# Relative-position attention with experts: the two clipped operand sets become one set with six more contraction rows

**Trace summary.** One profiled execution on the slowest core, in us unless ns is written; L12 is line 12 of the kernel. 1 busy time (PEld: TensorE's weight loads), 2 busy tenths in 40 slices (PEclk: granted clock), 3 DMA queues, 4 the chain that ended last, 5 costly groups with the idle time before them and its releaser, 6 DMA issues.

```text
span 570.9 us, 16039 instructions; the slowest of 8 cores (558.1 to 570.9 us)
## 1 busy us (share of the span) xinstructions
PE 451.4 (79%) x5846; PEld 349.0 (61%) x5846; DVE 350.8 (61%) x1061; ACT 291.5 (51%) x698; POOL 279.8 (49%) x419
## 2 busy tenths in 40 slices
PE   0799853538899997759899996689899999988376
PEld 0568621325577775547687874567788867666254
DVE  5788637737656776536667575456566675766343
ACT  1204315235655666327655664436655776767352
POOL 9111286826643565245454654144554645598320
PEclk9976856578988999779999999869999999999687
DMA  8068753668452445777653546675744344646952
GB/s 243 24 224 236 185 162 116 217 189 255 120 167 72 136 129 166 211 235 205 181 157 103 144 138 196 201 232 182 193 131 138 108 131 117 178 133 89 61 91 91
DMA packets 81548, 89.79 MB, mean 157 GB/s; under 512 B 7623, under 2 KB 62810, under 8 KB 81472
## 3 DMA queue, kind: packets, MB, share of 16 engines
q1 hardware_dynamic: 79936, 85.62, 50.8%
q0 software_dynamic: 1536, 3.15, 5.1%
HBM read 54.07 MB, written 35.72 MB: 157 GB/s over the span
## 4 chain that ended last, share of the span: by engine, by line
PE 43%; DMA 29%; SPq 12%; DVE 9%; issue 4%; ACT 3%; DVEq 0%; POOL 0%; POOLq 0%; ACTq 0%
DMA prow<-prob 15%; PE po L645 9%; SPq L347 7%; DMA skew<-qlin 7%; PE lg L589 5%; PE pk L558 4%; PE tpx L602 4%; PE aux L682 4%; PE tpy L618 4%; PE aux L690 4%; SPq L444 2%; PE tpy L602 2%; PE pk L544 2%; DMA qa<-opnd_a 1%; DMA xt<-in_x 1%
## 5 line engine op out<-in xcount | busy, mean ns | idle before, releaser
L925 ACT ACTIVATE probT<-tpx 128x512 f32<-128x512 f32 x128 | 77.2, 604 | 101.0 <-PE tpx L602 92.9
L1281 DVE TENSOR_REDUCE least<-lg 128x1 f32<-128x512 f32 x128 | 88.1, 688 | 53.8 <-PE lg L589 50.6
L974 POOL TENSOR_TENSOR unfolded<-band,consts 128x256 f32<-128x256 f32 x128 | 92.1, 733 | 31.8 <-DVE least L1316 22.6
L1312 DVE TENSOR_REDUCE least<-lg 128x1 f32<-128x256 f32 (+1 forms) x128 | 54.9, 429 | 61.5 <-PE lg L589 60.0
L937 ACT ACTIVATE prob<-lg,nmax 128x256 f32<-128x256 f32 x128 | 60.6, 473 | 41.8 <-DVE nmax L1320 31.8
L645 PE MATMUL po<-probT,vals 128*18 128x128 f32 (+1 forms) x2048 | 80.4, 290 | 0.7 <-POOL nearA L1032 0.5
L589 PE MATMUL lg<-kb,qb 96*128 96x384 bf16 (+2 forms) x224 | 65.3, 310 | 6.8 <-DMA kb<-opnd_b 6.8
L589 PE MATMUL lg<-ka,qa 96*128 96x128 bf16 (+5 forms) x288 | 69.7, 274 | 0.1
L1018 POOL TENSOR_SCALAR mfull<-nmax 128x4 f32<-128x4 f32 x32 | 8.4, 262 | 121.1 <-DVE nmax L1320 121.1
L618 PE MATMUL tpy<-consts,prob 128*128 128x128 f32 x256 | 57.1, 307 | 7.4 <-ACT probT L942 6.4
L645 PEld LDWEIGHTS po<-probT,vals 128*18 128x18 f32 (+1 forms) x2048 | 50.5, 102 | 14.8 <-issue 7.5
(11 more groups left out here) (188 smaller groups left out, 976.1 us busy)
## 6 DMA issues: line engine op xcount, KB each, us to landing
prow<-prob SPq DMA_DIRECT2D x96, 128.0 KB
band<-skew SPq DMA_DIRECT2D x16, 576.0 KB, 5.2
near<-prow SPq DMA_DIRECT2D x64, 128.0 KB
wi<-in_wi SPq DMA_DIRECT2D x16, 512.0 KB, 5.4
xn<-in_wo SPq DMA_DIRECT2D x16, 512.0 KB, 5.5
skew<-qlin SPq DMA_DIRECT2D x14, 512.0 KB, 7.3
prow<-prob SPq DMA_DIRECT2D x32, 96.0 KB
qb<-opnd_b SPq DMA_DIRECT2D x16, 96.0 KB
```

Source lines behind the costliest of these rows:

```text
L925: a.activation(places(NT // 2, NT), tpx[:], ACT.Exp, scale=-1.0).then_inc(tpx_read, 1)
L974: p.tensor_tensor(unfolded[:, n % NU], band[:, hd % NB, t:t + 2].rearrange("p s c -> p (s c)"), fmask[:], ALU.mult).then_inc(unfolded_read ...
L1281: v.tensor_reduce(found[:, 0:1], bank(far_bank(n)), AX.X, ALU.min).then_inc(far_least, 1)
L1312: v.tensor_reduce(found[:, 1:2], yb[:, end:], AX.X, ALU.min)
```

**Starting point.**

| | us |
|---|---|
| timed runs, median of 3 | 595.89 |
| timed runs, lowest and highest | 567.29 and 596.95 |
| the profiled execution, its own time | 572.73 |
| span of its slowest core (core 5), 16,039 instructions | 570.9 |
| spans of the other cores | 558.1 to 568.2 |

**Computes.**

```python
import jax, jax.numpy as jnp

def layernorm(x):                                   # eps 1e-5, no scale or shift
    return (x - x.mean(-1, keepdims=True)) / jnp.sqrt(x.var(-1, keepdims=True) + 1e-5)

def attention(x, Wq, Wk, Wv, Eq, Ek, Ev):           # x (8, 1024, 256), 16 heads of 16
    r = jnp.arange(1024)
    rel = jnp.clip(r[:, None] - r[None, :], -64, 64) + 64
    proj = lambda W: jnp.einsum('bsd,de->bse', x, W).reshape(8, 1024, 16, 16).transpose(0, 2, 1, 3)
    q, k, v = proj(Wq), proj(Wk), proj(Wv)
    a_q, a_k, a_v = Eq[rel], Ek[rel], Ev[rel]
    logits = (jnp.einsum('bhld,bhmd->bhlm', q, k) + jnp.einsum('bhld,lmd->bhlm', q, a_k)
              + jnp.einsum('bhmd,lmd->bhlm', k, a_q) + jnp.einsum('lmd,lmd->lm', a_q, a_k)) / 4.0
    attn = jax.nn.softmax(logits, axis=-1)
    out = jnp.einsum('bhlm,bhmd->bhld', attn, v) + jnp.einsum('bhlm,lmd->bhld', attn, a_v)
    return out.transpose(0, 2, 1, 3).reshape(8, 1024, 256)

def experts(x, w_router, wi, wo):                   # 8 groups of 1024 tokens, top 2 of 8 experts, capacity 128
    dispatch, combine = routing(x, w_router)        # rank of each token in its expert by a cumulative sum
    h = jax.nn.gelu(jnp.einsum('gech,ehf->gecf', jnp.einsum('gth,gtec->gech', x, dispatch), wi))
    return jnp.einsum('gech,gtec->gth', jnp.einsum('gecf,efh->gech', h, wo), combine)

def reference(x, Wq, Wk, Wv, Eq, Ek, Ev, w_router, wi, wo):
    xn = layernorm(x)
    return x + attention(xn, Wq, Wk, Wv, Eq, Ek, Ev) + experts(xn, w_router, wi, wo)
```

**Change tried.** Only one set of queries and keys is stored. What the other clipped side adds to a score is a number for each query, a number for each key, and a constant; two small matmuls make them for all heads (`base_sums`), they are split into three bf16 parts (`sums`) and read back as six more contraction rows: 105 rows in all, for both kinds of scores, where there were 96 and 99. Each head's keys stand twice side by side in `ka`, once with these rows filled and once with them cleared, so that every run of keys is one contiguous piece of one tensor. The reading of the first position chunks has three tiles at a time as before; in the steps it is two tiles a step instead of three. The operand loads of the later groups come one head every 8 steps, where they came in 8 steps running. Four of the eight value tiles, the third projection unit, the routing's softmax and choice, and the ranks move from the prologue into steps 0 to 8. The first group's skewed rows come into a buffer of their own and are added to the band by VectorE; the first key chunks are read by ScalarE and VectorE in turn. Layer normalisation goes by halves.

```diff
+KF = KX + 6
...
+SQ = S // 4
...
-NH0 = 3
...
-QL_PER_STEP, QL_FROM, RQ_FROM = 3, 1, 21
+QL_FIRST, QL_CHUNKS = 3, -(-ST // 3)
+QL_PER_STEP, QL_FROM, RQ_FROM = 2, 1, 21
 QL_STEPS = -(-ST // QL_PER_STEP)
-LOAD_LAG = (2, 2, 2, 1)
-RANKS_AT, ROWS_AT = 1, 3
-PARTS_AT = 4
+LOAD_LAG = 2
+ROUTE_AT, RANKS_AT, ROWS_AT, SCATTER_AT = 1, 5, 6, 7
+PARTS_AT, LOW_PART_AT, SUMS_AT = 2, 4, 5
+V_BEFORE = 4
+CLEAR_AT = 8
 RQ_W = 16
...
-PROJECT_AT, HIGH_AT, REST_AT, MIDDLE_AT, LOW_AT = 1, 3, 4, 5, 6
+PROJECT_AT, EVACUATE_AT, SUMS_LATE_AT = (0, 2), (1, 3), 5
...
-        ka, qa = sb("ka", [KX, 2, GH, S + 2 * PAD], BF16), sb("qa", [KX, 2, GH, S], BF16)
-        kb, qb = sb("kb", [KX, NH0, S], BF16), sb("qb", [KX, NH0, S], BF16)
+        ka, qa = sb("ka", [KF, 2, GH, 2 * S], BF16), sb("qa", [KF, 2, GH, S], BF16)
         vals = sb("vals", [P, H, NT, VW])
...
-                def load_b(hd):
-                    for dst, op in ((qb, OP_Q), (kb, OP_K)):
-                        load_slots(dst[:, hd % NH0], opnd_b, op, hd, b_in[hd % NH0])
...
+                def load_sums(op, hd, dst, done):
+                    half, r = divmod(hd, PAIR)
+                    first, n, row = (0, 2 * PARTS, r) if op == OP_Q else (PARTS, PARTS, PAIR + r)
+                    src = bass.AP(sums_d.tensor, ((half * P + row) * 2 * PARTS + first) * SQ, [[SQ, n], [CG * 2 * PARTS * SQ, QD], [1, SQ]])
+                    sp.dma_start(dst, src).then_inc(done, 16)
+                def load_q(g, j):
+                    hd = GH * g + j
+                    load_slots(qa[:, g % 2, j], opnd, OP_Q, hd, qa_in[g % 2][j])
+                    load_sums(OP_Q, hd, qa[ONES:ONES + 2 * PARTS, g % 2, j], qa_in[g % 2][j])
+                def load_k(g, j):
+                    hd = GH * g + j
+                    for version in range(2):
+                        load_slots(ka[:, g % 2, j, version * S:(version + 1) * S], opnd, OP_K, hd, ka_in[g % 2][j])
+                    load_sums(OP_K, hd, ka[KX + PARTS:KF, g % 2, j, 0:S], ka_in[g % 2][j])
+                def load_first(op, part, version=0, done=None):
+                    dst, slots = ((qa, Q_SLOTS), (ka, K_SLOTS))[op]
+                    for slot, of in enumerate(slots):
+                        if of == part:
+                            sp.dma_start(dst[slot * HD:(slot + 1) * HD, 0, :, version * S:(version + 1) * S],
+                                         opnd[op, part].rearrange("(h e) n -> e h n", e=HD)[:, 0:GH]).then_inc(done, 16)
+                def store_part(u, part):
+                    src, (_, op, h), ready = (hi, mid, lo)[part], units[u], (hi_ready, mid_ready, lo_ready)[part]
+                    sp.wait_ge(ready[u], 1)
+                    sp.dma_start(opnd[op, part, h * P:(h + 1) * P], src[:, op]).then_inc(part_out[op][part], 16)
...
+                    dst = band[:, hd % NB].rearrange("p s c -> p (s c)") if g else skewed_first[:, j]
+                    sp.dma_start(dst, src).then_inc(skew_in[j], 16)
...
-                def group_loads(g, n):
-                    order = [("q", 0), ("q", 1), ("q", 2), ("k", 0), ("k", 1), ("k", 2), ("q", 3), ("k", 3)]
...
+                    if g < NG and what < 2:
+                        if g == 2 and j == 0 and what == 0:
+                            for op in range(2):
+                                for part in range(PARTS):
+                                    sp.wait_ge(part_out[op][part], 32)
+                            sp.wait_ge(sums_out, 32)
                         ge(sp, tpy_done, NT * (GH * (g - 2) + j + 1))
                         ge(sp, rq_done, NCH * (g - 1))
-                        load_a(OP_Q if what == "q" else OP_K, g, j)
+                        (load_q, load_k)[what](g, j)
...
-                    if g + 1 < NG:
-                        group_loads(g + 1, at)
-                    if n % NT == 0 and n // NT + 1 < H and n >= NT:
-                        hd = n // NT + 1
-                        ge(sp, tpy_done, NT * (hd - NH0 + 1))
-                        load_b(hd)
+                    group_loads(n)
...
+                store_part(0, 0)
+                skew_store(0, 0)
+                store_part(1, 0)
+                store_part(0, 1)
+                skew_store(0, 1)
+                sp.wait_ge(rows_set, 1)
+                sp.wait_ge(tail_out, 16)
+                skew_load(0, 0)
+                store_part(0, 2)
+                store_part(1, 1)
+                sp.wait_ge(part_out[OP_K][0], 16)
+                load_first(OP_K, 0, 1, k_first)
+                skew_store(0, 2)
+                skew_load(0, 1)
+                store_part(1, 2)
+                store_sums(0)
+                sp.wait_ge(part_out[OP_K][1], 16)
+                load_first(OP_K, 1, 1, k_first)
+                sp.wait_ge(part_out[OP_Q][0], 16)
+                load_first(OP_Q, 0, 0, q_first)
+                sp.wait_ge(part_out[OP_K][2], 16)
+                load_first(OP_K, 2, 1, k_first)
+                skew_store(0, 3)
+                for part in (1, 2):
+                    sp.wait_ge(part_out[OP_Q][part], 16)
+                    load_first(OP_Q, part, 0, q_first)
+                for part in range(PARTS):
+                    load_first(OP_K, part, 0, k_second)
+                sp.wait_ge(sums_out, 16)
+                for j in range(GH):
+                    load_sums(OP_Q, j, qa[ONES:ONES + 2 * PARTS, 0, j], q_first)
+                    load_sums(OP_K, j, ka[KX + PARTS:KF, 0, j, 0:S], k_second)
+                skew_load(0, 2)
+                skew_load(0, 3)
...
-                        keys = ka[:, g % 2, :, PAD:PAD + S].rearrange("k h (t c) -> k h t c", c=P)[:, :, :, (c + PAD) % P]
+                        keys = ka[0:KX, g % 2, :, S:].rearrange("k h (t c) -> k h t c", c=P)[:, :, :, (c + PAD) % P]
...
                 def scores(n, half):
                     hd, t = divmod(n, NT)
-                    par, j, s0 = hd // GH % 2, hd % GH, hd % NH0
-                    if t == 0:
-                        pe.wait_ge(b_in[s0], 2 * 16 * len(RUNS) * (hd // NH0 + 1))
...
+                    queries, keys = qa[0:KF, par, j, t * P:(t + 1) * P], ka[0:KF, par, j]
                     if half:
                         ge(pe, prob_ready, n - 1)
                         ge(pe, far_least, n)
                     to = bank(far_bank(n) if half else near_bank(n))
-                    for base, key, count, col in runs(t, NT // 2 * half, NT // 2 * (half + 1)):
-                        last = t_.matmul(to[:, col:col + count], queries[base], keys[base][:, key:key + count], start=True, stop=True)
...
                 def far(k, to, first, last_place, col):
                     hd, t = divmod(k, NT)
-                    par, j, s0 = hd // GH % 2, hd % GH, hd % NH0
...
+                    par, j = hd // GH % 2, hd % GH
                     for at in range(first, last_place):
-                        p0, c0 = 0, col + (at - first) * P
-                        for base, key, count in spans(t, key_tile(t, at)):
-                            last = t_.matmul(to[p0:p0 + count, c0:c0 + P], keys[base][:, key:key + count], queries[base], start=True, stop=True)
-                            p0 += count
+                        key, c0 = position(t, at), col + (at - first) * P
+                        last = t_.matmul(to[:, c0:c0 + P], ka[0:KF, par, j, key:key + P], qa[0:KF, par, j, t * P:(t + 1) * P], start=True, stop=True)
                     return last
                 def far_probs(k):
                     pe.wait_ge(rows_ready, k // QD + 1)
-                    pe.wait_ge(rows_shared, k // QD + 1)
...
+                def base_sums(to):
+                    moves = ((0, proj[:, OP_Q]), (0, None), (1, proj[:, OP_K]))
+                    for m, (which, moving) in enumerate(moves):
+                        for j in range(QD):
+                            src = cols_s[:, 4:5].to_broadcast([P, SQ]) if moving is None else moving[:, SQ * j:SQ * (j + 1)]
+                            last = t_.matmul(to[CG * j:CG * (j + 1), 0:SQ], pickers[:, which], src, start=m == 0, stop=m == 2)
+                    last.then_inc(sums_done, 1)
...
+                for c in range(V_BEFORE):
                     ge(pe, v_read, c - 2)
-                    p0 = 0
-                    for _, key, count in spans(0, c):
...
+                pe.wait_ge(k_second, 16 * (SLOTS + GH))
                 pe.wait_ge(tabq_ready, 1)
                 scores(0, 1)
                 for n in range(END + 1):
                     if n < STEPS:
                         scores(n, 0)
+                    if n in PROJECT_AT:
+                        u = 2 + PROJECT_AT.index(n)
+                        pe.wait_ge(proj_ready, 4 if u == 2 else 6)
+                        project(u, 0)
+                        project(u, 1)
+                    if n == SUMS_LATE_AT:
+                        pe.wait_ge(proj_ready, 8)
+                        base_sums(tpx)
+                    if n == 0:
```

(149 more changed lines are left out.)

527 lines of the change are left out of this document (237 added, 290 removed).

**Outcome.** The kernel now needs 6.8% less time.

The changed kernel takes 531.45 us (median; 530.35 to 534.27) against 572.14 us for the kernel before in the same comparisons: a ratio of 0.932, 95% interval 0.929 to 0.935. The profiled execution took 530.03 us with a span of 528.2 us on its slowest core (570.9 before), and every core gained.

A forecast was written before the change was run, and what follows sets the result against it. It took SyncE's list to bound the prologue, skew-store waits the group starts, TensorE the following stretch. 18 - 7 + 20 + 13 = 44 us off 572.7 gives 529, put at 533 for overlap; range 508 to 562.

The forecast's parts named there:

- 18 us less prologue: Before the first near probability: SyncE's second set of stores and loads and other moved work leave, 18 us off.
- 7 come back as moved work: Steps 0 to 8: work moved out of the prologue comes again there, giving 7 us back.
- 20 us at the starts of the head groups: Three group starts: spread loads and two rows a step give skew stores more steps to land, 20 us off.
- 13 us from fewer matmul pieces: TensorE, every step: fewer score and wrap-tile matmuls, 0.1 us a step, 13 us over 128 steps.
- The rival: Early steps wait on each other, prologue's 25 us given back, group starts keep waits: about 585 us; slower given 0.03.

**Why the prediction was right in its total and wrong in the size of its terms.**

The forecast was 533 us, about 40 us below the kernel before's profiled execution; the kernel takes 531.45 us. Its sum had 18 us less prologue, of which 7 come back as moved work, 20 us at the starts of the head groups, and 13 us from fewer matmul pieces. That the total came so close is luck: the terms for the prologue and the pieces were too large, the one for the group starts was too small.

**The main cause.** The gain comes from when things are issued around the starts of the head groups. Of the 40 us, 27 are the two pacings, two position rows a step instead of three and the operand loads of later groups spread instead of in eight steps running. With both put back, all else changed, the kernel takes 558.3 us; with three rows alone 538.6 us (7.5 us more than the changed kernel), with bunched loads alone 548.6 us (17.6 us more). Two rows a step put alone into the kernel before gave 9 us (562.45 against 571.8). The profile agrees: steps 32 to 48 went from 68 to 55 us and steps 64 to 80 from 66 to 51, and back to 69 us each with both put back. The price of bunching was measured on the changed kernel's own, longer list of loads, so how much of the old kernel's time its smaller bunch cost is not measured by itself.

**Right: the group starts' excess, and what made it; too small: its size.** The prediction saw that a step at a group start takes longer than elsewhere, and named the wait for the skew stores and the bunch of loads. It took 20 us off for three starts, though it had counted 15 us of excess in one of them. The two later starts gave 29 us by the table of steps, and the two pacings 27 us by the runs. The first start, with the moved work in it and its operand loads still in eight steps running, gave 1 us.

**The waits of one engine are not its price.** The 34.3 us in which VectorE waited for skew stores fell to 4.3 us with two rows a step in the kernel before, and the time fell by 9 us. In the kernel with bunched loads no such wait is in the list, and the starts are slow all the same: SyncE issues loads without a pause, the load of the experts' weights stands among them, and TensorE stops for 4.84 us until it has landed.

**The step that failed: 18 us off the prologue.** The prediction took SyncE's list of stores and loads as what held the last 20 us before the first near probability, and its second half as gone. That probability starts at 80.8 us before and at 79.0 after, 1.8 us sooner. The rows of the kernel before, of TensorE at the first key chunk of the band and at the first scores:

```profile
61.76 1.08 PE L558 MATMUL pk<-ka,tabk 99*128 99x32 bf16 x16 [0.86 <-DMA ka<-opnd_a]
...
78.41 0.64 PE L589 MATMUL lg<-kb,qb 96*128 96x512 bf16 x2 [6.82 <-DMA kb<-opnd_b]
```

and of the changed kernel:

```profile
62.67 1.09 PE L584 MATMUL pk<-ka,tabk 99*128 99x32 bf16 x16 [0.28 <-DMA ka<-opnd]
...
70.36 0.61 PE L613 MATMUL lg<-ka,qa 105*128 105x512 bf16 x1
...
71.18 3.55 PE L725 MATMUL tpx<-xnT,wq 128*128 128x512 f32 x4
...
74.57 1.88 PE L725 MATMUL tpy<-xnT,wq 128*128 128x512 f32 x4
76.28 1.03 PE L743 MATMUL po<-wv,xnT 128*128 128x256 f32 x4
```

The wait of 6.82 us for the second set's keys is gone, and the first scores start 8 us sooner (70.4 against 78.4). But the keys for the band arrive no sooner (62.67 against 61.76): they come through the store of their own last part and the load of it. In the changed kernel's chain:

```profile
47.61 9.78 DMA opnd<-lo
...
57.41 5.13 DMA ka<-opnd
```

And of the 8 us, 6 go at once. The projection unit and the value tile that left the prologue run on TensorE between the scores of step 0 and the first near probability, and ScalarE takes that value tile first and then loads a function table, which in the kernel before it had done at 54.08 us:

```profile
77.35 0.37 ACT L930 COPY vals<-po 128x256 f32<-128x256 f32 x1 [6.93 <-PE po L743]
...
77.74 1.28 ACT L1000 ACT_TABLE_LOAD   x1
79.03 0.47 ACT L1000 ACTIVATE prob<-lg,nmax 128x256 f32<-128x256 f32 x1
```

The extreme that this probability needs was ready at 74.3 us.

**The 7 us that come back.** The moved work did come again in the first steps: steps 0 to 8 take 37.5 us instead of 33.6, with VectorE busy for 30.4 us in them instead of 23.5. At step 8 the changed kernel is 2 us behind the kernel before, where the sum, 18 less 7, had it 11 us ahead.

**A prologue that ends sooner gave nearly nothing.** With GpSimd's long memsets moved behind the normalisation the first near probability came 4.7 us sooner still (74.3 us), and the time was 529.9 us against 531.0, within the intervals. The lead was gone by step 80. Even a right prologue term would have been a poor forecast of the end.

**Too large: the pieces.** 13 us were put down, 0.1 us a step. Cutting the matmuls into as many pieces as before cost 5 us (536.1 us), with an interval that reaches to nothing. Steps 96 to 124, in which the changed kernel makes no position rows and loads no operands, take 70.4 us after, at least 74.0 before, and 71.9 with the pieces put back. The pieces are thus some 1.6 us in 28 steps, which would be 7 us over all 128 (an estimate). A matmul's 244 ns in a row overlaps its neighbours, and is not what leaving it out saves: 512 of them with a mean of 226 ns make up 51.7 us of busy time, not 116.

**Not in the sum: the tail.** It neither gave nor took much: from step 124 to the end 42.9 us before and 42.0 after. What its chain runs through has changed. Before, it is a store of near probabilities (`prow`), after, it is the last gather of the experts' results, for which VectorE waits 15.4 us (the first line is of the kernel before, the other two are of the changed one):

```profile
529.44 15.31 DMA prow<-prob
...
491.45 15.94 DMA band<-eout,row_from
...
DVE xn L1434 <- DMA band<-eout,row_from: 15.4, 1, 15.4
```

**The rival came in part.** The prediction's strongest way to a slower kernel, 585 us, was that the early steps wait on each other, that this eats the prologue's gain (put at 25 us, more than the 11 that the sum itself had kept of it), and that the group starts keep their waits. The first 8 steps did become 4 us longer and ate the 1.8 us; the group starts lost their waits.

**What stays open.** 13 us of the gain remain with both pacings put back. Some 5 to 7 of them may be the pieces; the single set's fewer stores and loads, the freed VectorE copies and the prologue share the rest, and were not tried apart. Of the 3.6 to 3.9 us gained in steps 96 to 124 the pieces are some 1.6; the kernel before still loads its second set there, six issues a head.

**What to carry to other kernels.**

Where one engine issues all transfers in program order, spread a bulk of loads over the steps that have room, even if their number stays the same: here the same loads in eight steps running cost 17.6 us, though the transfer engines were little more than half busy in the slow stretch. Measure a gain at the start of a pipeline where it counts, many steps later or at the end, before giving it a place in a sum. And take the idle time before an engine's instructions as a pointer to a cause and not as its price.

**What the runs showed of the hardware.**

GpSimd's memsets held VectorE's small operations up until they ended. In the changed kernel a VectorE operation on 128x4 numbers that was dispatched at 8.14 us took 1.86 us and ended at 10.00, when GpSimd's memset that had begun at 6.47 us ended (9.98); the same operation took 0.17 us at 20.77 us, with no memset beside it. A second one, dispatched at 12.13 us, ended at 13.62, with the memset of 10.09 us (13.60). With the memsets moved both took 0.17 us. That fits the Trainium skill (SBUF — State Buffer, section "Who interferes with whom"), by which VectorE and GpSimd share a pair of ports under an exclusive lock that is held for a whole instruction. The page also says that a VectorE instruction with at most one input in SBUF, outside its two-port modes, does not contend, and the statistics of the layer normalisation bear that out here: four of them took 1.41 us beside the memsets and 1.39 us without.
